# Edge loop of a graph kernel: one-hot buffers at fixed addresses, waits per pair of visits, limits of five groups loaded at once

### What is the reference?

```python
def _L0_gnn_ref(x, src, dst, etypes, basis, comp, loop_weight, bias_param):
    W = jnp.einsum('rb,bio->rio', comp, basis)          # 8 relations from 4 bases
    H = jnp.einsum('ni,rio->nro', x, W)
    msg = H[src, etypes]
    agg = jax.ops.segment_sum(msg, dst, num_segments=N_NODES)
    return agg + x @ loop_weight + bias_param
...
edge_index = jnp.stack([src, dst])
x = x + _L0_gnn_ref(_layernorm(x, axis=-1), src, dst, edge_type_8, ...)
x = x + _L0_ffn_ref(_layernorm(x, axis=-1)[None], ...)[0]
x = x + _L1_gnn_ref(_layernorm(x, axis=-1), edge_index, ...)   # needs the counts of (src, dst)
x = x + _L1_ffn_ref(_layernorm(x, axis=-1)[None], ...)[0]
```

### Which lines change?

In the edge loop, for TensorE and VectorE:

- The first pair of visits of a group always uses one-hot buffers 0 and 1, every later pair buffers 2 and 3, both for keys and for weighted one-hots. Before, the four key buffers rotated by a counter, and there were two weighted buffers instead of four. The waits for a free buffer follow from that: a later pair waits for the pair before it, a first pair's visits for the visits four before.
- VectorE makes both keys of a pair, then both weighted one-hots; TensorE does both key products, then both weighted products. TensorE waits once per pair for landed rows, keys and weighted one-hots.
- The ring is addressed by a byte offset, worked out once for each visit, and TensorE's inner loop counts in the landed counter itself.
- The limits of the five groups of a tile are loaded together into five registers; before, each group's word was loaded one group ahead, after the first pair of visits.

```diff
-        ring16 = mid.anew().take(RING * ROW, P, BF16).rearrange("p (u n) -> p u n", u=RING)
+        ring_bytes = mid.anew().take(RING * ROW, P, U8)
...
-        hot_rel = rows.take(2 * BW).rearrange("p (u n) -> p u n", u=2)
+        hot_rel = rows.take(KBUF * BW).rearrange("p (u n) -> p u n", u=KBUF)
...
+        def tile_words(engine, g):
+            _, words = nc.values_load_multi_w_load_instructions(visit[0:1, bass.ds(g + VOFF, JT)], engines=[engine.engine],
+                                                                min_val=VISIT_MIN, max_val=VISIT_MAX)
+            return words
...
-            def hots(g, col, deep):
+            def hots(g, col, deep, base):
                 n = dve.snap(made, min_val=0, max_val=NGRP * PAD)
-                at = dve.snap((n >> 1) % 2 * 2, min_val=0, max_val=KBUF - 2)
+                behind = base + 1
+                for u in range(2):
+                    dve.wait_ge(key_used, n + (u + behind))
+                    nc.vector.tensor_scalar(hot_key[:, base + u, :], key_win[:, deep, :],
+                                            key_of[:, bass.ds(col + u, 1)], None, ALU.is_equal).then_inc(key_hot, 1)
                 for u in range(2):
                     c = bass.ds(col + u, 1)
-                    dve.wait_ge(key_used, n + (u + 1))
-                    nc.vector.tensor_scalar(hot_key[:, bass.ds(at + u, 1), :].rearrange("p a n -> p (a n)"), key_win[:, deep, :],
-                                            key_of[:, c], None, ALU.is_equal).then_inc(key_hot, 1)
-                    dve.wait_ge(used, n + (u + RING - 1))
+                    dve.wait_ge(used, n + (u + behind + RING - KBUF))
                     nc.vector.scalar_tensor_tensor(
-                        out=hot_rel[:, u, :].rearrange("p (b n) -> p b n", b=NB),
+                        out=hot_rel[:, base + u, :].rearrange("p (b n) -> p b n", b=NB),
...
-            def hot_lane(at, tile, lane, deep):
+            def hot_lane(at, tile, lane, deep, v):
                 g = at + lane
-                v = dve.snap(ahead, min_val=VISIT_MIN, max_val=VISIT_MAX)
...
-                hots(g, first, deep)
-                look_ahead(g + 1)
+                hots(g, first, deep, 0)
                 with dve.Fori(first + 2, end, 2) as c:
-                    hots(g, c, deep)
+                    hots(g, c, deep, 2)
...
-            def two_visits(g, deep, new=False):
-                n = pe.snap(summed, min_val=0, max_val=NGRP * PAD)
-                i = pe.snap(landed, min_val=RING - 4, max_val=RING + NGRP * PAD)
-                key_at = pe.snap((n >> 1) % 2 * 2, min_val=0, max_val=KBUF - 2)
+            def pair_of_visits(g, deep, i, base, new=False):
+                pe.reg_add(summed, summed, 2)
+                n = pe.snap(summed, min_val=2, max_val=NGRP * PAD)
+                pe.wait_ge(landed_ok, i + 2)
+                at = [pe.snap(i % RING * (4 * ROW), min_val=0, max_val=4 * (RING - 1) * ROW)]
+                pe.wait_ge(key_hot, n)
+                at.append(pe.snap((i + 1) % RING * (4 * ROW), min_val=0, max_val=4 * (RING - 1) * ROW))
+                if new:
+                    pe.wait_ge(a_ev, g + 1)
                 for u in range(2):
-                    at = bass.ds(pe.snap((i + u) % RING, min_val=0, max_val=RING - 1), 1)
-                    pe.wait_ge(landed_ok, i + (u + 1))
-                    pe.wait_ge(key_hot, n + (u + 1))
-                    if new and u == 0:
-                        pe.wait_ge(a_ev, g + 1)
-                    mm(bank[deep][:, 0:KEYS], ring16[:, at, 2 * D:2 * ROW].rearrange("p a n -> p (a n)"), hot_key[:, bass.ds(key_at + u, 1), :].rearrange("p a n -> p (a n)"),
+                    mm(bank[deep][:, 0:KEYS], ring_bytes[:, bass.ds(at[u] + 4 * D, 2 * P)].bitcast(BF16), hot_key[:, base + u, :],
                        start=new and u == 0, stop=True, skip_group_check=True).then_inc(key_used, 1)
-                    if new and u == 0:
-                        pe.wait_ge(z_ev, g + 1)
-                    pe.wait_ge(rel_hot, n + (u + 1))
-                    mm(bank[3 + deep][0:BW, 0:D], hot_rel[:, u, :], ring[:, at, 0:D].rearrange("p a n -> p (a n)"),
+                pe.wait_ge(rel_hot, n)
+                if new:
+                    pe.wait_ge(z_ev, g + 1)
+                for u in range(2):
+                    mm(bank[3 + deep][0:BW, 0:D], hot_rel[:, base + u, :], ring_bytes[:, bass.ds(at[u], 4 * D)].bitcast(F32),
                        start=new and u == 0, stop=True, skip_group_check=True).then_inc(used, 1)
-                pe.reg_add(summed, summed, 2)
-                pe.reg_add(landed, landed, 2)
...
-            def look_ahead(g):
-                pe.reg_mov(ahead, pe.value_load(visit[0:1, bass.ds(g + VOFF, 1)], min_val=VISIT_MIN, max_val=VISIT_MAX))
...
-                two_visits(g, deep, True)
-                look_ahead(g + 1)
-                with pe.Fori(2, visits, 2):
-                    two_visits(g, deep)
+                i = pe.snap(landed, min_val=RING - 4, max_val=RING + NGRP * PAD)
+                pair_of_visits(g, deep, i, 0, True)
+                pe.reg_add(landed, landed, visits)
+                end = pe.snap(landed, min_val=RING, max_val=RING + NGRP * PAD)
+                with pe.Fori(i + 2, end, 2) as c:
+                    pair_of_visits(g, deep, c, 2)
...
             with pe.Fori(0, BODIES) as i:
                 for lane in range(BODY):
-                    group(i * BODY + HEAD, i * BODY_TILES + HEAD_TILES, lane, (HEAD + lane) % DEEP)
+                    if lane % JT == 0:
+                        words = tile_words(pe, i * BODY + (HEAD + lane))
+                    group(i * BODY + HEAD, i * BODY_TILES + HEAD_TILES, lane, (HEAD + lane) % DEEP, words[lane % JT])
```

More of the change, by code:

```diff
@@ L820, in add_sum @@
                 nc.vector.tensor_tensor(xt, xt, bank[7][0:TP, 0:D], ALU.add).then_inc(agg_read, 1)
-            ahead = dve.alloc_register("ahead")
-            def look_ahead(g):
-                dve.reg_mov(ahead, dve.value_load(visit[0:1, bass.ds(g + VOFF, 1)], min_val=VISIT_MIN, max_val=VISIT_MAX))
-            def hot_lane(at, tile, lane, deep):
+            def hot_lane(at, tile, lane, deep, v):
                 g = at + lane
-                v = dve.snap(ahead, min_val=VISIT_MIN, max_val=VISIT_MAX)
                 first = known(dve, from_reg, v & (FIRSTS - 1), 1, PRE + CH - 4)
@@ L840, in hot_lane @@
                     add_sum(tile + (lane // JT - 2))
-            look_ahead(FG)
-            for lane in range(FG, HEAD):
-                hot_lane(0, 0, lane, lane % DEEP)
+            for lane in range(HEAD):
+                if lane % JT == 0:
+                    words = tile_words(dve, lane)
+                if lane >= FG:
+                    hot_lane(0, 0, lane, lane % DEEP, words[lane % JT])
             with dve.Fori(0, BODIES) as i:
                 for lane in range(BODY):
-                    hot_lane(i * BODY + HEAD, i * BODY_TILES + HEAD_TILES, lane, (HEAD + lane) % DEEP)
+                    if lane % JT == 0:
+                        words = tile_words(dve, i * BODY + (HEAD + lane))
+                    hot_lane(i * BODY + HEAD, i * BODY_TILES + HEAD_TILES, lane, (HEAD + lane) % DEEP, words[lane % JT])
             add_sum(NT - 2)
@@ L1533, in _ @@
             pe.reg_mov(landed, RING)
-            back, ahead, to_reg = (pe.alloc_register(n) for n in ("back", "ahead", "to"))
-            def two_visits(g, deep, new=False):
-                n = pe.snap(summed, min_val=0, max_val=NGRP * PAD)
-                i = pe.snap(landed, min_val=RING - 4, max_val=RING + NGRP * PAD)
-                key_at = pe.snap((n >> 1) % 2 * 2, min_val=0, max_val=KBUF - 2)
-                for u in range(2):
-                    at = bass.ds(pe.snap((i + u) % RING, min_val=0, max_val=RING - 1), 1)
-                    pe.wait_ge(landed_ok, i + (u + 1))
-                    pe.wait_ge(key_hot, n + (u + 1))
-                    if new and u == 0:
-                        pe.wait_ge(a_ev, g + 1)
-                    mm(bank[deep][:, 0:KEYS], ring16[:, at, 2 * D:2 * ROW].rearrange("p a n -> p (a n)"), hot_key[:, bass.ds(key_at + u, 1), :].rearrange("p a n -> p (a n)"),
-                       start=new and u == 0, stop=True, skip_group_check=True).then_inc(key_used, 1)
-                    if new and u == 0:
-                        pe.wait_ge(z_ev, g + 1)
-                    pe.wait_ge(rel_hot, n + (u + 1))
-                    mm(bank[3 + deep][0:BW, 0:D], hot_rel[:, u, :], ring[:, at, 0:D].rearrange("p a n -> p (a n)"),
@@ new lines, in _ @@
+            back, to_reg = (pe.alloc_register(n) for n in ("back", "to"))
+            def pair_of_visits(g, deep, i, base, new=False):
[7 more added lines that the diff above has]
+                    pe.wait_ge(a_ev, g + 1)
+                for u in range(2):
+                    mm(bank[deep][:, 0:KEYS], ring_bytes[:, bass.ds(at[u] + 4 * D, 2 * P)].bitcast(BF16), hot_key[:, base + u, :],
```

(20 more changed lines are left out.)

### What does the profiler show before the change?

One profiled execution on the slowest core, in us unless ns is written; L12 is line 12 of the kernel. 1 busy time (PEld: TensorE's weight loads), 2 busy tenths in 40 slices (PEclk: granted clock), 3 DMA queues, 4 the chain that ended last, 5 costly groups with the idle time before them and its releaser, 6 DMA issues.

```text
span 1701.8 us, 35416 instructions
## 1 busy us (share of the span) xinstructions
PE 1400.2 (82%) x5839; PEld 799.0 (47%) x5840; DVE 889.0 (52%) x2539; ACT 422.5 (25%) x1300; POOL 555.4 (33%) x600
## 2 busy tenths in 40 slices
PE   2778887888888788887888738998699979997998
PEld 1546643444444444444444415565344454445555
DVE  8566466666665565655555358943620150004666
ACT  2311122222223232232333212311100140014433
POOL 3210077777776565554555540000000000000000
PEclk7699999999999999999999969999799999999999
DMA  3410044444443343332333320000000000001000
GB/s 98 124 30 1 1 120 132 130 130 131 132 130 108 103 115 103 102 96 83 98 97 94 87 56 1 1 0 28 2 0 0 0 0 0 0 0 49 13 24 25
DMA packets 41688, 103.94 MB, mean 61 GB/s; under 512 B 10754, under 2 KB 23945, under 8 KB 41565
## 3 DMA queue, kind: packets, MB, share of 16 engines
q0 software_dynamic: 25776, 86.40, 18.6%
q1 hardware_dynamic: 15789, 16.15, 3.3%
HBM read 96.75 MB, written 5.76 MB: 60 GB/s over the span
## 4 chain that ended last, share of the span: by engine, by line
PE 37%; issue 33%; DVE 11%; DMA 8%; POOL 3%; DVEq 3%; ACTq 2%; ACT 2%; POOLq 0%; SPq 0%
DMA mid<-h_table,slots 7%; PE bank L1552 7%; PE bank L1547 6%; PE bank L1825 3%; PE bank L1615 3%; PE bank L1627 3%; DVE mid L808 3%; POOL mid L501 3%; PE bank L1708 3%; PE bank L1579 2%; DVE low L898 2%; DVE low L895 2%; PE bank L1698 2%; DVEq L808 1%; PE bank L1806 1%
## 5 line engine op out<-in xcount | busy, mean ns | idle before, releaser
L501 POOL DMA_INDIRECT mid<-h_table,slots x527 | 505.1, 958 | 424.7 <-ACT slots L1196 316.5
L1552 PE MATMUL bank<-mid,rows 128*100 x1324 | 405.8, 388 | 0.0
L808 DVE TENSOR_SCALAR mid<-rows,low 128x500 uint16 x662 | 245.4, 371 | 239.3 <-PE bank L1547 180.6
L1547 PE MATMUL bank<-mid 128*128 x662 | 253.2, 382 | 138.5 <-DVE mid L808 80.9
L1779 PE MATMUL bank<-adj,mid 125*128 (+1 forms) x1200 | 257.3, 376 | 10.4 <-DVE mid L978 9.8
L811 DVE SCALAR_TENSOR_TENSOR rows<-node_no,dst_of,low 128x100 f32 (+1 forms) x662 | 212.6, 321 | 65.1 <-PE bank L1552 58.7
L1547 PEld LDWEIGHTS bank<-mid 128*128 x662 | 63.7, 96 | 329.4 <-issue 322.7
L1552 PEld LDWEIGHTS bank<-mid,rows 128*100 128x100 f32 x1324 | 178.8, 166 | 41.8 <-issue 5.5
L1779 PEld LDWEIGHTS bank<-adj,mid 125*128 (+1 forms) x1200 | 116.8, 97 | 150.4 <-DVE mid L978 10.1
L1196 ACT ACTIVATE slots<-src_of (+1 forms) x527 | 107.9, 205 | 319.7 <-PE bank L1552 202.5
L484 POOL TENSOR_TENSOR rstd<-veps,half 125x4 f32 (+1 forms) x20 | 20.4, 1018 | 324.5 <-DVE veps L595 324.5
(11 more groups left out here) (295 smaller groups left out, 1614.5 us busy)
## 6 DMA issues: line engine op xcount, KB each, us to landing
mid<-h_table,slots POOLq DMA_INDIRECT x527, 2.9
h_table<-adj SPq DMA_DIRECT2D x5, 560.0 KB
X<-in_x SPq DMA_DIRECT2D x5, 448.0 KB
out_dram<-X SPq DMA_DIRECT2D x5, 448.0 KB
mid<-in_L_ffn_w SPq DMA_DIRECT2D x2, 1024.0 KB
rows<-in_L_gnn_basis SPq DMA_DIRECT2D x1, 1024.0 KB
adj<-in_L_ffn_eW SPq DMA_DIRECT2D x1, 512.0 KB
adj<-in_L_ffn_eb SPq DMA_DIRECT2D x1, 500.0 KB
```

Of the source, the lines that this page charges most:

```text
L501: pool.indirect_dma_start(ring[:, u, :], None, h_table, bass.IndirectOffsetOnAxis(slots[:, u:u + 1], 0)).then_inc(gathered[u], 16)
L808: nc.vector.tensor_scalar(hot_key[:, bass.ds(at + u, 1), :].rearrange("p a n -> p (a n)"), key_win[:, deep, :], key_of[:, c], None, ALU.is ...
L1547: mm(bank[deep][:, 0:KEYS], ring16[:, at, 2 * D:2 * ROW].rearrange("p a n -> p (a n)"), hot_key[:, bass.ds(key_at + u, 1), :].rearrange("p ...
L1552: mm(bank[3 + deep][0:BW, 0:D], hot_rel[:, u, :], ring[:, at, 0:D].rearrange("p a n -> p (a n)"), start=new and u == 0, stop=True, skip_gr ...
```

### How long did it take before?

| | |
|---|---|
| median of 3 runs | 1701.94 us (1700.70 to 1704.12) |
| the profiled execution: time, span | 1703.46 us, 1701.8 us |
| TensorE, VectorE, GpSimd, ScalarE busy, share of span | 82%, 52%, 33%, 25% |
| mean granted clock of TensorE, share of full | 0.949 |
| edge loop in the trace | about 240 to 960 us |

### What was expected?

Gathers pace the edge loop from 260 to 500 us, TensorE with its register work from 500 to 955 us. Savings of 44 and some 25 us sum to 69 us, cut to 48 us: 1654 us predicted, range 1625 to 1692.

### Did it help?

The kernel now needs 1.2% less time.

The changed kernel takes 1681.3 us (median; 1679.17 to 1684.03) against 1701.33 us: a ratio of 0.988, with a 95% interval of 0.9859 to 0.9901. It is 20 us faster, where 48 us were forecast, and lies inside the stated range.

A forecast was written before the change was run, and what follows sets the result against it.

The forecast's parts named there:

- The first stretch: Edge loop from 260 to 500 us: GpSimd starts a gather every 1.26 us, TensorE can't go faster, so no gain.
- The pace of a gather, 1.26 us: Edge loop from 500 to 955 us: 274 gathers can't take below 345 us, a bound that cuts the 69 us sum.
- The load taken from four groups of five: Edge loop behind 500 us: look-ahead load gone in four of five of 69 groups, about 0.8 us each, 44 us saved.
- The shorter address work: Edge loop behind 500 us: 0.1 to 0.2 us off each of 191 pairs, some 25 us saved.
- The hand-over by two buffers: Later pairs share two buffers, so VectorE and TensorE hand over pair by pair; second reason to cut the 69 us sum.
- The warning: Later pairs: one-hots and products partly in turn, 0.4 us in each of some 230, kernel about 1715 us; slower 0.08.
- 1.8 us a group unaccounted for: Groups of 6.6 us from 500 to 955 us: some 1.8 us left after visits, products and transposes, in gaps before weight loads.

### Why the prediction had the direction and missed the size

**The main cause.** The change took 20 us off because it does two things that work against each other. Its shorter and fewer instructions around the products are worth 64 us: the changed kernel with each group's word loaded singly, one group ahead, took 1639.75 us against 1703.92. Its loads of five words at once, at the start of each tile of five groups, give 41 us back: with them the kernel takes 1681.3 us. (64 - 41 = 23 and not 20, since the kernel before took 1701.33 us in one set of runs and 1703.92 in the other.)

**The first stretch.** Forecast: gathers pace the loop from 260 to 500 us, so nothing is gained. Right: 191 gathers in 240 us before and after, and group 29 (counted from 0, of 100) ended its visits at 499.83 us before, 501.35 us in the changed kernel and 499.69 us with single loads. The pace of a gather, 1.26 us, was also one of two reasons to cut the sum from 69 to 48 us. Behind 500 us it did not bind: even with single loads a gather started only every 400 / 280 = 1.43 us.

**The load taken from four groups of five: the step that failed.** The forecast took 0.8 us off four groups in five, 44 us in all, and priced the fifth group's load, now of five words, like that of one word. Removing the single loads is worth nearly what was said: with the tile loads alone put into the kernel before, the groups without a load fell from 6.41 to 5.73 us. But a tile's first group rose from 6.28 to 9.02 us, and the whole kernel took 1703.18 us, no change. In the changed kernel the first group of a tile takes 8.10 us. Doubling the load showed its price directly: 2.6 us more standing on VectorE and 2.8 us on TensorE for one five-word load.

Where the 2.8 us go can be read from rows that list TensorE's instruction stream ("PEldq": smallest, median and largest duration in ns, first and last start). The load of one word in the kernel before (L1584), then that of five words in the changed kernel (L356):

```profile
L1584 PEldq TENSOR_LOAD <-rows x69: 297/302/313, 503.2 to 952.6; - x69
L1584 PEldq FUSED_REGOPS  x69: 167/168/173, 503.6 to 953.0; - x69
L1584 PEldq SEQ_ASSERT  x69: 18/18/18, 503.8 to 953.2; - x69
...
L356 PEldq FUSED_REGOPS  x82: 46/146/168, 502.1 to 916.3; - x82
L356 PEldq SEQ_ASSERT  x70: 18/18/18, 503.1 to 916.6; - x70
L356 PEldq TENSOR_LOAD <-rows x14: 598/1236/1247, 502.2 to 913.9; - x14
```

The load itself grew from 0.30 to 1.24 us, and every word still has its own two register instructions behind it (70 asserts for 14 loads), which with the pauses between them fill the rest. So joining saved little time in all: 2.8 us for five words, against 5 x 0.68 = 3.4 us for five single loads at what each cost the kernel before. What it did was to put that time into one piece. The rows of before had only the single load; five times the 0.8 us that the forecast gave one, 4 us at each of the 14 tile starts behind 500 us, would have bounded the loss at 14 x (4 - 0.8) = 45 us, as much as the whole saving.

**Its place.** That the load stands at a tile's start is the smaller part. Products are still queued there too. In one tile start of the changed kernel it began at 708.8 us, and TensorE's last transposes ended at 709.93 + 0.34 = 710.27, so some 1.5 us of it were covered:

```profile
709.93 0.34 PE L1570 MATMUL bank<-ident,low 100*128 100x100 f32 x2
...
L356 PEldq TENSOR_LOAD <-rows x1: 1234/1234/1234, 708.8 to 708.8; - x1
```

Moved behind the four products of a first pair, the five-word load still left a gap of 2.58 us, where a single one leaves 0.50 us, and the kernel took 1676.73 us.

**The shorter address work.** Forecast: 25 us. In size this was too low, and it is the second term that missed: four weighted buffers alone gave nothing (1704.08 us), with the order and waits per pair they gave 14.6 us, and fixed key buffers, byte addresses and the single counter another 50 us when loads were single. The forecast also added it to the saved loads as if the two were separate. They take the same gap. Other groups took 6.41 us before, 5.73 without the single load, 5.62 with the short instruction stream and the single load, and 5.60 with both. Once TensorE's instructions for a pair are issued well ahead, one load runs while four products are still queued (0.50 us of gap against 0.43 without). The Trainium skill, "Perfetto Trace Analysis", section "Sequencer Loop", says that each engine's sequencer pushes engine instructions into a queue and executes control instructions itself. The trace agrees: the five-word load above ran while TensorE was still at queued products, and the single load left the gap at 0.50 us.

**The hand-over by two buffers.** It was feared that later pairs, with buffers 2 and 3 only, would cost more. They cost less: from a second pair to the third 1.81 us before (mean), 1.74 us in the changed kernel and 1.62 us in the kernel with single loads. The warning that this could cost 0.4 us in each of 230 later pairs also counted the pairs of the whole loop; behind 500 us there are 191 - 69 = 122.

**A reading of the rows.** The forecast found 1.8 us a group unaccounted for and pointed at 181.7 us of gaps. Over 69 groups these are 2.6 us each: they also hold the short gaps inside a pair (0.23 us), which its 0.63 us for a visit had already counted.

**What the forecast did not have: the clock.** From 500 us on the granted clock is 0.96 in the changed kernel, 0.99 before and 0.99 with single loads. It falls to 1.2 GHz behind some of the tile starts. Four weighted products in the tile start at 714.85 us took longer than in another, at 646.92 us, which kept 2.4 GHz (in the last two rows the number behind the two busy times of L1557 is the granted clock):

```profile
646.92 1.08 PE L1557 MATMUL bank<-mid,rows 128*100 x4
...
714.85 1.91 PE L1557 MATMUL bank<-mid,rows 128*100 x4
...
646.00:648.00 2.00, 1.07 (x4) 0.58 (x4) 1.00 0.46 118
714.00:717.00 3.00, 2.03 (x5) 1.01 (x4) 0.50 0.50 131
```

First groups of a tile with six visits took 9.5 us where the clock fell (mean of four) and 7.7 us where it did not (mean of three), so a fall costs 1.9 us there; with single loads such a group took 5.8 us. So part of the 41 us is the clock's, and an estimate can be worked out. A granted clock of 0.96 over 435 us is about 0.04 x 2 x 435 = 35 us at the lower level; with single loads it is 0.01 x 2 x 400 = 8 us. Work at half speed loses at most half of the difference, some 14 us. The rest, 27 us or more, is the standing itself. No run separated the two: keeping TensorE busy with products of zeros ahead of the load made the kernel slower (1713.87 us), since the load then began later.

### What carries over to other kernels?

Before several small register loads are joined into one, price the joined one: here the load grew from 0.30 to 1.24 us with five words, each word kept its own register instructions, and it all stands in one piece. A single load that comes behind work already queued can be free, while five words in the same place are not. When two parts of a change shorten the same gap, don't add them; ask what is left of the gap once either is made. And register work between products was the larger lever here, though it shows in no busy time: the "issue" waits before the products are the rows to watch (186 us before, 133 us after, key and weighted products together), and the rows of the instruction stream price a single instruction.

### What was not expected of the hardware?

- A load of five words into registers, with the instructions behind it, held VectorE for 2.6 us and TensorE for 2.8 us (a second load added to the first). The load alone took TensorE 1.24 us, that of one word 0.30 us. A single word behind four queued products widened TensorE's gap by 0.07 us.
- With TensorE standing 2.4 us once in five groups, the granted clock was 0.96 over the stretch; with the load doubled (5.2 us) it was 0.91 from 500 to 900 us.
- 32 products of zeros put ahead of a load did not hide it: the load began 1.0 us after the first of them, and TensorE stood 2.77 us after the last.
